# Inputs of the first units in buffers of the experts, loaded a slot sooner and split ahead of the norm rows

## The edit

The input parts of A1 and A2 go to the two halves of `x2t16` (the turned rows that the experts read later), instead of A1 alone to half of `x1t16`; near the end B6 takes `xt16` instead of B7. The load of an input is issued one slot sooner, for unit s+4, at the head of SyncE's slot or, where the unit before it is of the same kind, behind the gathers. ScalarE casts the input behind the third pair of exponentials instead of behind the values, and GpSimd subtracts it ahead of the rope sum of q and of the norm rows; the addition of the output bias moves to the next slot. SyncE gathers for the transposed scores before it gathers for the scores of a unit A. Two fills of VectorE move to its start.

```diff
--- before.py
+++ after.py
@@ -169,9 +169,9 @@
         def in16(a, n):
 
 
-            if (a, n) == ("A", 1):
-                return x1t16[:, 1]
-            if (a, n) == ("B", NG - 1):
+            if a == "A" and n in (1, 2):
+                return x2t16[:, n - 1]
+            if (a, n) == ("B", NG - 2):
                 return xt16[:]
             return (xt16 if a == "A" else ct16)[:]
 
@@ -312,20 +312,17 @@
                 sp.dma_start(row, neg_max_t[a][:]).then_inc(max_stacked[a], 16)
 
             def slot(s):
-                u, v, w, after = unit(s), unit(s + 1), unit(s + 2), unit(s + 3)
-                if after:
-                    load_input(*after)
+                u, v, w, later = unit(s), unit(s + 1), unit(s + 2), unit(s + 4)
+
+                waits = later and unit(s + 3)[0] == later[0]
+                if later and not waits:
+                    load_input(*later)
                 if w:
                     a, n = w
                     free_scratch(a, n)
                     if a == "A":
                         spill(a, n, "q")
                         spill(a, n, "k")
-                        if n == 0:
-                            sp.wait_ge(zeroed[a], ZERO_FILLS[a])
-                        stack_for_scores(a, n, "q")
-                        if n not in BY_SCALAR:
-                            stack_for_scores(a, n, "k")
                     else:
                         spill(a, n, "k")
                         if n == 0:
@@ -333,16 +330,24 @@
                             sp.wait_ge(cleared, CLEARED)
                         stack_for_scores(a, n, "k")
                         spill(a, n, "q")
-                if u and v and u[0] == v[0]:
+                if v and (s == -1 or (u and u[0] == v[0])):
                     stack_for_t(*v, "q")
                     stack_for_t(*v, "k")
+                if w and a == "A":
+                    if n == 0:
+                        sp.wait_ge(zeroed[a], ZERO_FILLS[a])
+                    stack_for_scores(a, n, "q")
+                    if n not in BY_SCALAR:
+                        stack_for_scores(a, n, "k")
                 if v and not (v[0] == "A" and v[1] in BY_SCALAR):
                     maxima(*v)
                 if w and a == "B":
                     stack_for_scores(a, n, "q")
-                if w and not (v and v[0] == a):
+                if w and s > -2 and not (v and v[0] == a):
                     stack_for_t(a, n, "q")
                     stack_for_t(a, n, "k")
+                if waits:
+                    load_input(*later)
                 if v and v[0] == "A":
                     n = v[1]
                     if n > 0:
@@ -361,6 +366,7 @@
             sp.dma_start(bias[:], biases).then_inc(loaded, 16)
             for dst, src in ((rows3, row_consts), (v_bias, v_biases), (den_ones, c_den_ones), (spread, c_spread)):
                 sp.dma_start(dst[:], src).then_inc(loaded, 16)
+            load_input("A", 1)
             slot(-2)
             slot(-1)
             sp.dma_start(wo[:], weights[:, W_OA:NW]).then_inc(wo_in, 16)
@@ -405,26 +411,32 @@
                 pool.tensor_tensor(dst, source, rstd[j][:].unsqueeze(2).to_broadcast([P, TILES, D]),
                                    ALU.mult).then_inc(normed[j], 1)
 
+            def add_out_bias(n):
+                if n == 0:
+                    pool.wait_ge(out_bias_ready, 1)
+                pool.wait_ge(normed["A"], n + 1)
+                if n >= 3:
+                    pool.wait_ge(res_ready["B"], n - 2)
+                pool.tensor_tensor(x1b[:, n % 3], res["A"][:], out_bias.to_broadcast([P, TILES, D]),
+                                   ALU.add).then_inc(biased, 1)
+
             def slot(s):
                 u, v, w, after = unit(s), unit(s + 1), unit(s + 2), unit(s + 3)
+                before = unit(s - 1)
                 done = normed_at(s)
                 if w and w[0] == "B":
                     rope_sum_and_lo(w[1], "k", 1)
+                if after:
+                    input_lo(*after)
+                if before and before[0] == "A":
+                    add_out_bias(before[1])
+                if w and w[0] == "B":
                     rope_sum_and_lo(w[1], "q", 2)
                 if done is not None:
                     norm_rows(done, "C", moe[:, done % 2], moe[:, done % 2])
-                if after:
-                    input_lo(*after)
                 if u and u[0] == "A":
                     n = u[1]
                     norm_rows(n, "A", res["A"][:], res["A"][:])
-                    if n == 0:
-                        pool.wait_ge(out_bias_ready, 1)
-                    pool.wait_ge(normed["A"], n + 1)
-                    if n >= 3:
-                        pool.wait_ge(res_ready["B"], n - 2)
-                    pool.tensor_tensor(x1b[:, n % 3], res["A"][:], out_bias.to_broadcast([P, TILES, D]),
-                                       ALU.add).then_inc(biased, 1)
                 if u and u[0] == "B":
                     n = u[1]
                     if n >= 2:
@@ -753,11 +765,13 @@
 
             def input_hi(a, n):
                 act.wait_ge(in_loaded[a], 16 * n + 16)
-                if (a, n) == ("A", 2):
+                if (a, n) == ("A", 3):
                     act.wait_ge(v_written["A"], 1)
+                elif (a, n) == ("B", NG - 2):
+                    act.wait_ge(v_written["A"], NG)
                 elif (a, n) == ("B", NG - 1):
-                    act.wait_ge(v_written["A"], NG)
-                elif n > 0 and (a, n) != ("A", 1):
+                    act.wait_ge(v_written["B"], NG - 2)
+                elif n > 0 and not (a == "A" and n < 3):
                     act.wait_ge(v_written[a], n)
                 act.copy(in16(a, n)[:, 0, :], (xt if a == "A" else ct)[:]).then_inc(in_hi[a], 1)
 
@@ -842,8 +856,8 @@
 
             def turned_hi(a, n):
                 act.wait_ge(x_turned[a], n + 1)
-                if a == "A" and n == 1:
-                    act.wait_ge(v_written["A"], 2)
+                if a == "B" and n < 2:
+                    act.wait_ge(v_written["A"], n + 2)
                 if a == "A" and n >= 2:
                     act.wait_ge(q_written["B"], 2 * n - 2)
                 if a == "B" and n >= 2:
@@ -893,6 +907,8 @@
                         turned_hi(*before)
                     if t == 1 and w and w[0] == "B":
                         roped_hi(w[1], "k", 1)
+                    if t == 2 and after:
+                        input_hi(*after)
                 if w and w[0] == "B":
                     roped_hi(w[1], "q", 2)
                 if before and before[0] == "B":
@@ -911,8 +927,6 @@
                 for i in (s + 1, s + 2):
                     if values_at(i) == s:
                         place_v(*unit(i))
-                if after:
-                    input_hi(*after)
                 silus(s, 1)
                 silus(s, 2)
                 silus(s, 3)
@@ -1170,13 +1184,13 @@
                 dve.tensor_tensor(out_bias[:, 0, :], place["out_bias"][:, 0:D], rows3[:, 0, :], ALU.add)\
                    .then_inc(out_bias_ready, 1)
 
+            dve.memset(q_rows["A"][96:128], 0.0).then_inc(zeroed["A"], 1)
+            dve.memset(k_rows["A"][96:128], 1.0).then_inc(zeroed["A"], 1)
             dve.wait_ge(w_hi_ready, 1)
             weight_lo(raw_b[:, W_QA:W_QB], W_QA, W_QB)
             dve.wait_ge(in_hi["A"], 1)
             dve.tensor_tensor(xt16[:, 1, :], xt[:], xt16[:, 0, :], ALU.subtract).then_inc(in_split["A"], 1)
             slot(-2)
-            dve.memset(q_rows["A"][96:128], 0.0).then_inc(zeroed["A"], 1)
-            dve.memset(k_rows["A"][96:128], 1.0).then_inc(zeroed["A"], 1)
             dve.wait_ge(first_in, 32)
             dve.tensor_copy(ident16[:], ident[:]).then_inc(ident_ready, 1)
             dve.wait_ge(loaded, 16 * 7)
```

## The computation

```python
def attn(x):                        # A: self-attention inside each of 64 sequences of 64 tokens
    q, k, v = heads(x @ w_qkv.T)    # 16 heads of 8
    return concat(softmax(q @ k.T * 8 ** -0.5) @ v) @ w_out.T
def xattn(x, c):                    # B: keys and values from ctx_1024; a token sees itself and all before it
    q = rope(x @ q_w.T + q_b) * 8 ** -0.5
    k, v = rope(c @ k_w.T + k_b), c @ v_w.T + v_b
    return concat(softmax(masked(q @ k.T)) @ v) @ o_w.T + o_b
def ffn(x):                         # C: best 2 of 8 experts, and a shared one behind a sigmoid gate
    routed = sum(combine[:, e] * (silu(x @ w1[e]) @ w2[e]) for e in range(8))
    shared = sigmoid(x @ shared_gate_w) * ((silu(x @ gate) * (x @ up)) @ shared_down)
    return routed + shared
x = layernorm(x + attn(x))
x = layernorm(x + xattn(x, ctx_1024))
x = layernorm(x + ffn(x))           # x, ctx_1024: 64 x 64 x 128, float32
```

## The kernel as it stood

| | before |
|---|---|
| time, median of 3 runs | 458.83 us (456.36 to 459.27) |
| the profiled execution: its time | 458.93 us |
| the profiled execution: its span | 456.3 us |
| TensorE matmul busy | 385.5 us (84%) |
| VectorE, ScalarE, GpSimd busy | 320.6, 223.9, 171.7 us |
| TensorE busy in 10 to 20, 20 to 30, 30 to 40 us | 2.88, 5.80, 4.81 us |
| its mean granted clock in those stretches | 0.72, 0.50, 0.58 |
| TensorE busy in 70 to 80, 80 to 90 us | 6.26, 6.47 us |
| TensorE busy in 140 to 180, 180 to 220, 220 to 260 us | 39.37, 38.02, 38.68 us |
| first gathers of A0 issued / first scores of A0 | 13.78 us / 19.32 us |
| key blocks of A1 issued by ScalarE | 27.47 to 31.02 us |

### One profiled run, no edit

The page is one execution under the profiler, slowest core; times in us unless marked ns, Lnnn a source line. Parts: engine busy times, 40 slices in busy tenths (PEclk is TensorE's granted clock), DMA queues, the critical chain, the costliest instruction groups (busy, mean ns, idle before and its releaser), DMA issues.

```text
span 456.3 us, 18150 instructions
## 1 busy us (share of the span) xinstructions
PE 385.5 (84%) x7780; PEld 287.1 (63%) x7780; DVE 320.6 (70%) x934; ACT 223.9 (49%) x400; POOL 171.7 (38%) x167
## 2 busy tenths in 40 slices
PE   3429696689599999999999999999979998797892
PEld 1106464466477777767776777777667786675671
DVE  2494464366558768876988698868887688398874
ACT  3314255344446466646665666564625556624330
POOL 8429352417401623262236323634535240222122
PEclk9658998799979999999999999999989999999897
DMA  7482728733773177416743583356331812000001
GB/s 225 144 258 75 233 104 202 165 96 101 150 205 105 51 148 184 125 50 139 165 111 105 127 187 84 97 143 108 106 62 40 175 41 59 4 4 0 24 1 46
DMA packets 26591, 50.74 MB, mean 111 GB/s; under 512 B 3984, under 2 KB 17040, under 8 KB 24976
## 3 DMA queue, kind: packets, MB, share of 16 engines
q1 hardware_dynamic: 26160, 48.77, 41.9%
q10 hardware_dynamic: 352, 0.82, 0.6%
HBM read 34.63 MB, written 14.68 MB: 108 GB/s over the span
## 4 chain that ended last, share of the span: by engine, by line
PE 66%; DVE 14%; DMA 5%; issue 5%; ACT 3%; POOL 3%; SPq 2%; ACTq 1%; POOLq 0%; DVEq 0%
PE bank L546 13%; PE bank L654 12%; PE bank L591 7%; PE bank L482 6%; PE bank L622 6%; PE bank L600 6%; PE bank L484 5%; PE bank L483 5%; DMA q_rowsB<-scratch_qB 3%; DVE moe L1093 3%; PE bank L537 2%; DVE stats L1004 2%; DVE neg_maxB L981 1%; PE bank L610 1%; SPq L280 1%
## 5 line engine op out<-in xcount | busy, mean ns | idle before, releaser
L821 ACT ACTIVATE probs<-bank 128x512 f32<-128x512 f32 x128 | 69.5, 596 | 47.3 <-PE bank L546 46.1
L1093 DVE SCALAR_TENSOR_TENSOR moe<-bank,gate,moe 128x128 f32<-128x128 f32 x256 | 72.0, 344 | 14.7 <-PE bank L654 13.7
L654 PEld LDWEIGHTS bank<-w,act_h 128*128 128x128 f32 x576 | 73.2, 194 | 11.3 <-ACT act_h L840 4.6
L654 PE MATMUL bank<-w,act_h 128*128 128x128 f32 x576 | 76.5, 281 | 2.6 <-ACT act_h L840 2.5
L840 ACT ACTIVATE act_h<-bank 128x512 f32<-128x512 f32 x72 | 41.7, 592 | 70.5 <-PE bank L484 70.0
L600 PE MATMUL bank<-probs,den_ones 128*32 128x64 f32 x2048 | 55.9, 222 | 4.5 <-issue 4.3
L981 DVE TENSOR_REDUCE neg_maxA<-bank 128x8 f16<-128x512 f32 x64 | 41.1, 688 | 19.9 <-PE bank L546 19.8
L981 DVE TENSOR_REDUCE neg_maxB<-bank 128x8 f16<-128x512 f32 x64 | 41.2, 689 | 18.4 <-PE bank L546 18.4
L600 PEld LDWEIGHTS bank<-probs,den_ones 128*32 128x32 f32 x2048 | 40.4, 112 | 6.0 <-issue 6.0
L622 PE MATMUL bank<-wo,ctx_s 128*64 128x128 f32 x512 | 33.6, 287 | 3.3 <-DVE ctx_s L997 3.1
L622 PEld LDWEIGHTS bank<-wo,ctx_s 128*64 128x64 f32 x512 | 29.6, 143 | 5.6 <-DVE ctx_s L997 4.2
(11 more groups left out here) (171 smaller groups left out, 764.2 us busy)
## 6 DMA issues: line engine op xcount, KB each, us to landing
q_rowsA<-scratch_qA SPq DMA_DIRECT2D x8, 384.0 KB
q_blockA<-scratch_qA SPq DMA_DIRECT2D x32, 96.0 KB
k_rowsA<-scratch_kA SPq DMA_DIRECT2D x8, 384.0 KB
k_blockB<-scratch_kB SPq DMA_DIRECT2D x16, 192.0 KB
q_rowsB<-scratch_qB SPq DMA_DIRECT2D x8, 384.0 KB
q_blockB<-scratch_qB SPq DMA_DIRECT2D x16, 192.0 KB
k_rowsB<-scratch_kB SPq DMA_DIRECT2D x8, 384.0 KB
k_blockA<-scratch_kA SPq DMA_DIRECT2D x24, 96.0 KB
```

The lines of the kernel that those rows point to most:

```text
L654: mm = pe.matmul(to[:, t * P:(t + 1) * P], source[:, t * P:(t + 1) * P], w2[:, e, :], start=True, stop=True)
L821: act.activation(probs[:, t % 2, half * 512:half * 512 + 512], place["t", a, n, t, half][:, :], ACT.Exp, scale=SCALE).then_inc(probs_ready ...
L1093: ins = dve.scalar_tensor_tensor(out=moe[:, n % 2, t, :], in0=place["expert", n, e][:, t * P:(t + 1) * P], scalar=gate[:, n % 2, t, column ...
```

## On the chip

The edit saved 1.4% of the run time.

| | before | changed |
|---|---|---|
| time, beside each other on one chip | 458.79 us, 4 runs | 452.22 us (450.68 to 452.96), 4 runs |
| ratio to before, 95% interval | | 0.9863 [0.9818, 0.9907] |
| the same two kernels, a second comparison | 456.05 us, 17 runs | 451.96 us, 6 runs: 0.9885 [0.9834, 0.9937] |
| the profiled execution: its time, its span | 458.93, 456.3 us | 450.68, 448.6 us |
| VectorE, ScalarE, GpSimd busy | 320.6, 223.9, 171.7 us | 328.3, 222.5, 173.6 us |

What follows compares the result with a forecast made beforehand. TensorE was taken to carry the kernel, so that time lost at the start stays lost; 4.3 + 3.1 + 2.6 - 1.3 = 8.7 us off 458.8 us gave 450.1 us, range 445.5 to 455.5 us.

Steps and rivals of the forecast that it cites:

- first term: Start, A2's input: split by about 25 us, its 7.8 us wait falls almost wholly and maxima start sooner, 4.3 us saved.
- the moved fills: Start, scores of unit A0, waiting for gathers until 19.3 us: only VectorE's moved fills help, by about 1 us.
- Second term: Ahead of B0's projection: B0 is split while the slot's exponentials run, so the 3.1 us wait goes.
- Third term: Between 58 and 130 us: most of the 2.6 us of TensorE's waits ending with later input splits goes.
- The end: Last part of the kernel: it should keep its time, as should the steady part.
- The charge of 1.3 us: Loss: 1 us for GpSimd's subtraction and output bias ahead of q's rope sum, 0.3 us for a cast between exponentials.

## Looking back

### Why the prediction was right in its outcome and wrong in its first term

The prediction was 450.1 us, with a range of 445.5 to 455.5, by a sum of 8.7 us saved. Measured were 452.22 us, 6.6 us saved, and by a second comparison 1.15%, some 5.2 us: inside the range, faster as forecast. The main cause of the measured outcome is that the input of unit B0 is split while the exponentials of the slot before its projection run, instead of behind ScalarE's DMA messages. With that one cast put back the changed kernel took 0.9987 [0.9954, 1.0019] of before, instead of 0.9863 and 0.9885, so 1.0 to 1.2% hang on it, 4.7 to 5.7 us. In a kernel with the casts and subtractions from A3 on in their old places, the same cast made 0.9926 out of 1.0044. The cast is necessary and not sufficient: put into the kernel before by itself it gained nothing. That the sum came out near is partly luck, as its largest term did not come.

- **First term, 4.3 us from the sooner split of A2: wrong, it did not come.** The step that failed: once A2's input is there, VectorE comes last, done with its mask copies at 34.1 us as before or 1 us sooner, and the maxima start 4.3 us sooner. They started 2.4 us later (40.51 us, before 38.12), and A0's context was copied at 47.4 and 47.3 us, before at 46.6 and 46.9. With A2's cast alone put back the kernel took 0.9852 of before, no more than with the change whole. Two things were left out:
  - **A collision.** The sooner split also set GpSimd's fills free at 22.7 us, and VectorE's mask copies went from 6.7 to 14.2 us and ended at 40.0 us. So VectorE did come last in the changed kernel, but late. In its two traces TensorE ran the products before 39 us at half speed (eight score products in 1.06 us, also in the one whose record has a granted clock of 1.00 there) and sped up at different times, by 39.2 and behind 40 us. In both it then idled 1.0 to 1.3 us until VectorE's maxima; A0's context came at 47.3 and 47.4 us, so what set it was the copies and not the clock.
  - **Key blocks and the clock behind them.** With the fills held back until the copies were done, VectorE idled 2.5 us ahead of the maxima. The scores waited for the key blocks of A1, which ScalarE began to issue at 26.1 us, until 35.2 us (34.9 in the changed kernel, 34.7 with A2's cast put back). Then TensorE was busy without a gap from 36 to 43 us, at a granted clock of 0.50 (1.2 GHz) until behind 40 us, where the two traces of before were back at 1.00 by 39 and by 40 us. A start of the scores 2.2 us sooner than the 37.4 of before became 0.4 to 0.8 us at A0's context (46.15 us). That the clock ate the difference is argued from these rows and was not tried by itself. Without the collision the time moved by 0.1 to 0.3% against the change, within the intervals.

  With A2's cast put back A0's context came at 45.48 us, 1.1 to 1.5 us sooner than before. There A2's projection still started 4 us sooner than before (31.2 us instead of 35.2), so that a small part of the term exists without the split at 22 us. The first scores of A0 start at 17.8 us instead of 19.3, 1.5 us sooner, where the prediction gave the moved fills 1 us.
- **Second term, 3.1 us ahead of B0's projection: right in kind, too small.** The wait is gone in each trace with the sooner cast, and the projection starts 5.3 us behind A0's context copy instead of 8.5. The slot is shorter by 2.3 us on average; by the times the cast is worth 4.7 to 5.7 us inside the change. Where the other 2 to 3.5 us lie is not shown: the trace of the change with that cast late is 2.3 to 4.3 us behind by A3's context, but 1.3 to 1.4 us of that were there ahead of the cast.
- **Third term, up to 2.6 us of the later splits: the waits are gone, their worth is not shown.** TensorE's waits with no releaser named rose by 2.2 us in the same stretch. A3's slot takes 22.2 and 22.4 us against 23.7 and 24.0 us, but 24.0 in the changed kernel with the fills held back. With the old order from A3 on the kernel took 0.9926 [0.9885, 0.9968], 0.8 us over the change by the medians; with B0's cast late the changed kernel took 0.9987, and with the old order from A3 on besides 1.0044, 2.2 us more by the medians.
- **The end, forecast to keep its time:** the slots from B5 to B7 take 67.9 to 69.4 us in the five traces with the new order from A3 on, and 68.4 to 71.3 us in the five with the old one, two of these with TensorE's clock low for a while around 335 us. On average it is 1.5 us less.
- **The charge of 1.3 us, 1 us of it for GpSimd's work ahead of q's rope sum: too large.** In the changed kernel the chain of work that ended last does run through the output bias into the rope sum of q:

```profile
62.87 1.28 POOL x1b L420
64.16 1.24 POOL rope_sum L395
...
65.42 0.63 ACT split_qB L789
...
66.18 1.17 POOL split_qB L399
```

But the rope sum also needs VectorE's products, and these end only shortly ahead of it:

```profile
62.36 1.40 DVE L975 SCALAR_TENSOR_TENSOR roped<-bank,bias_s,rows 128x512 f32<-128x512 f32 x2
...
64.11 1.28 POOL L395 TENSOR_TENSOR rope_sum<-roped 128x512 f32<-128x512 f32 x1
```

They end at 63.76 us, and the sum starts 0.35 us behind them, in the kernel before 0.08 us. In the second trace of the change GpSimd waits 0.82 us for VectorE there. So the work ahead cost 0.3 us once and nothing the other time.

So a term that did not come (4.3 us) was partly made good by B0's cast, which was worth more than its wait, and by a charge that was set too high.

What stays open: the same cast of B0 in the kernel before, with nothing else changed, gave 1.0011 [0.9974, 1.0047], though its trace shows a slot of 19.4 us. It counts only beside the rest of the change, and that is not the split of A2 at 22 us, since without it the change keeps its gain. Whether it is the order of gathers, the sooner loads, the moved fills or the 4 us by which A2's projection is sooner in any case was not tried. One trace of each kernel can't settle it, as single slots vary by up to 1.3 us between two traces of the same kernel.

### What to carry to other kernels

A wait that ends with an engine's work is worth only the distance to the next thing that ends there: look up when the transfers and the clock behind it would be ready before counting the wait as gained. An early operation in an engine's program also sets free what stands behind it; ask what that will collide with. And take an operation that others wait for out from behind DMA messages on the same engine: here most of the gain was gone when one 0.6 us cast went back behind 3 us of messages. Such a cast can still be worth nothing by itself: moved alone in the old kernel it gained nothing.

### What the runs showed of the hardware

- VectorE's copies between 16-bit buffers and GpSimd's fills took turns. The fill that started at 26.23 us ended at 29.00, 1.75 us behind the end of the copy at 27.25, and such a fill takes 1.80 us alone. The copy that started at 27.18 us ended at 31.15, 2.15 us behind that fill, and takes 2.27 us alone. The Trainium skill, page "SBUF — State Buffer", section "Who interferes with whom", says that a copy of VectorE in a two-port mode and a GpSimd instruction hold their shared ports for a whole instruction while the other blocks entirely; the trace agrees.
- The same took place in the kernel before: the subtraction of A2's input, started at 31.82 us beside a copy of 2.28 us, took 3.32 us instead of 1.15.
- The kernel before varied from 451.2 to 461.7 us over 17 runs on one chip, and its medians in the four comparisons were 458.8, 456.1, 456.1 and 455.6 us. Both traces of before had TensorE's clock low for a part of 330 to 340 us (0.83 on average), with TensorE busy for 7.7 of the ten microseconds there. In the changed kernel it was busy for 9.84 and 8.45 of them and the clock stayed at 1.00; so it did at 7.58 with B0's cast alone moved, and at 7.71 with the sooner casts of A1 and A2 only.
